# Attention heads with K/V projections interleaved into the score rounds and the softmax denominator summed on VectorE

**Profile.** One profiled execution on the slowest core, in us unless ns is written; L12 is line 12 of the kernel. 1 busy time (PEld: TensorE's weight loads), 2 busy tenths in 40 slices (PEclk: granted clock), 3 DMA queues, 4 the chain that ended last, 5 costly groups with the idle time before them and its releaser, 6 DMA issues.

```text
span 3357.3 us, 26660 instructions; the slowest of 8 cores (3343.2 to 3357.3 us)
## 1 busy us (share of the span) xinstructions
PE 2638.8 (79%) x11424; PEld 1114.8 (33%) x11424; DVE 483.8 (14%) x416; ACT 563.8 (17%) x509; POOL 157.7 (5%) x269
## 2 busy tenths in 40 slices
PE   1189776666677777677778699999999999999980
PEld 1134222222222222222223344444444444444430
DVE  4500111111100111111125600000000000000003
ACT  3311222222222222222222100000000000000001
POOL 0000000000000000000000000000000000011000
PEclk9999888888888888888887799999999999999995
DMA  4233000000000000000143344444444444555568
GB/s 119 100 75 63 7 13 13 7 13 13 13 13 13 13 13 13 13 13 7 28 81 117 76 75 76 76 77 78 76 76 76 76 77 68 75 76 70 74 107 150
DMA packets 67618, 186.30 MB, mean 55 GB/s; under 512 B 4912, under 2 KB 37680, under 8 KB 62256
## 3 DMA queue, kind: packets, MB, share of 16 engines
q0 software_dynamic: 64048, 159.43, 28.7%
q1 hardware_dynamic: 3456, 25.17, 2.5%
HBM read 302.06 MB, written 25.17 MB: 97 GB/s over the span
## 4 chain that ended last, share of the span: by engine, by line
PE 74%; ACT 9%; DVE 8%; DMA 3%; issue 3%; another core or an unknown queue 2%; ACTq 0%; DVEq 0%; POOL 0%; POOLq 0%
PE ps L588 13%; PE ps L599 13%; PE ps L645 12%; ACT abf L393 8%; PE ps L328 7%; PE ps L343 7%; PE ps L405 6%; PE ps L384 5%; PE ps L416 4%; PE ps L288 3%; DVE abf L437 3%; DVE afp L190 2%; DMA x2s<-afp 2%; ACT abf L243 1%
## 5 line engine op out<-in xcount | busy, mean ns | idle before, releaser
L645 PE MATMUL ps<-abf 128*128 128x512 bf16 x2048 | 448.4, 382 | 14.0 <-DVE abf L657 8.2
L588 PE MATMUL ps<-abf 128*128 128x512 bf16 x2048 | 457.0, 382 | 3.1 <-DVE abf L558 3.1
L599 PE MATMUL ps<-abf 128*128 128x512 bf16 x2048 | 455.5, 381 | 0.0
L384 PE MATMUL ps<-abf 128*128 128x512 bf16 x512 | 183.5, 496 | 252.7 <-ACT abf L393 252.7
L393 ACT ACTIVATE abf<-ps,afp 128x2048 bf16<-128x2048 f32 x128 | 251.8, 1967 | 469.2 <-PE ps L416 344.0
L645 PEld LDWEIGHTS ps<-abf 128*128 128x128 bf16 x2048 | 200.9, 98 | 261.5 <-issue 26.0
L588 PEld LDWEIGHTS ps<-abf 128*128 128x128 bf16 x2048 | 201.4, 98 | 248.1 <-issue 14.5
L599 PEld LDWEIGHTS ps<-abf 128*128 128x128 bf16 x2048 | 201.1, 98 | 243.9 <-issue 9.8
L328 PE MATMUL ps<-abf 128*128 128x512 bf16 x1024 | 251.3, 411 | 1.3 <-ACT abf L294 1.3
L405 PE MATMUL ps<-abf 128*1 128x512 bf16 x512 | 207.3, 578 | 36.2 <-ACT abf L393 36.2
L343 PE MATMUL ps<-abf 128*128 128x512 bf16 x1024 | 223.6, 379 | 0.0
(11 more groups left out here) (64 smaller groups left out, 1042.2 us busy)
## 6 DMA issues: line engine op xcount, KB each, us to landing
abf<-wg POOLq DMA_DIRECT2D x64, 512.0 KB, 5.2
abf<-wu POOLq DMA_DIRECT2D x64, 512.0 KB, 5.1
abf<-wd POOLq DMA_DIRECT2D x64, 512.0 KB, 5.5
afp<-xb SPq DMA_DIRECT2D x24, 1024.0 KB, 6.3
abf<-wq POOLq DMA_DIRECT2D x16, 512.0 KB, 6.2
abf<-wk POOLq DMA_DIRECT2D x16, 512.0 KB, 6.3
abf<-wv POOLq DMA_DIRECT2D x16, 512.0 KB, 6.2
abf<-wo POOLq DMA_DIRECT2D x4, 2048.0 KB, 34.4
```

The costliest lines, as they stand in the source:

```text
L384: op("t", lambda e, tc=tc, half=half, pair=pair, h=h: e.matmul(Pv(pair * 1024 + half * 512, [(1, 512)]), Bv(KSB + tc * 128, [(1, 128)]), B ...
L588: op("t", lambda e, slot=slot_g, kc=kc, half=half, gb=gb: e.matmul(Pv(gb * 512 + half * 512, [(1, 512)]), Bv(W3 + slot * 2048 + kc * 128, ...
L599: op("t", lambda e, slot=slot_u, kc=kc, half=half, ub=ub: e.matmul(Pv(ub * 512 + half * 512, [(1, 512)]), Bv(W3 + slot * 2048 + kc * 128, ...
L645: op("t", lambda e, hc=hc, qc=qc, i=i, base=base, j=j: e.matmul(Pv(qc * 512, [(1, 512)]), Bv(GMAP[hc] + qc * 128, [(1, 128)]), Bv(base + i ...
```

**Old kernel.**

| | us |
|---|---|
| time, median of 2 runs | 3551.61 (3372.48 to 3730.75) |
| the profiled execution's own time | 3358.84 |
| its span | 3357.3 |
| PE busy | 2638.8 (79%) |
| DVE busy | 483.8 (14%) |
| ACT busy | 563.8 (17%) |

**Reference program.**

```python
def attn(x, w_q, w_k, w_v, w_o):          # B=4, S=2048, D=2048, 16 heads of 128
    q = (x @ w_q.T).reshape(B, S, H, Hd)
    k = (x @ w_k.T).reshape(B, S, H, Hd)
    v = (x @ w_v.T).reshape(B, S, H, Hd)
    scores = jnp.einsum('bqhd,bkhd->bhqk', q, k) / sqrt(Hd)
    p = jax.nn.softmax(scores, axis=-1)
    return jnp.einsum('bhqk,bkhd->bqhd', p, v).reshape(B, S, D) @ w_o.T

def ffn(x, w_gate, w_up, w_down):          # hidden 8192
    return (silu(x @ w_gate.T) * (x @ w_up.T)) @ w_down.T

x = x + layernorm(attn(layernorm(x)))
x = x + layernorm(ffn(layernorm(x)))
```

**Patch.**

- The next head's K projection is issued in this head's rounds, one group of 16 matmuls in each, between the V products of the round before and the second pair of score tiles. Its V projection is issued after the last round, ahead of the broadcast. Both use banks 4 and 5; K gets two buffers in SBUF. The transposes of V follow the broadcast and use banks 0 to 3, where the score tiles go too.
- The exponential is taken per score tile (128x1024) instead of per pair.
- The matmuls with the column of ones are gone. VectorE adds the four exponential tiles of a round in bf16 (three adds) and adds the sum to an accumulator (a copy in the first round). The exponentials of the next round wait for this.
- One pair of matmuls with a 128x128 matrix of ones sums the accumulator over partitions and broadcasts at once. VectorE takes the reciprocal of the 128x1024 result and multiplies; then it copies the transposed V.

```diff
         def emit_scores_tc(tc, h=h):
...
+            w("s", tS, 16 * h + tc + 1)
+            w("s", tRd, 4 * h + r)
+            w("s", vsm, 4 * h + r)
+            op("s", lambda e, tc=tc, pair=pair: e.activation(
+                Bv(PTR + (tc % 4) * 1024, [(1, 1024)]),
+                Pv(pair * 1024, [(1, 1024)]),
+                AF.Exp, bias=Fv(ST + 17, [(1, 1)]), scale=QK), (sE, 1))
...
+        def emit_tree_round(r, h=h):
+            w("v", sE, 16 * h + 4 * (r + 1))
...
+            op("v", t1f, (vI, 1))     # WDA     = PTR[0] + PTR[1]   (128x1024 bf16)
+            op("v", t2f, (vI, 1))     # WDA+1024 = PTR[2] + PTR[3]
+            w("v", vI, vI.n)
+            op("v", t3f, (vI, 1))     # WDA = WDA + (WDA+1024)
+            w("v", vI, vI.n)
+            op("v", accf, (vsm, 1))   # RB  = WDA, or RB + WDA
+
         for r in range(4):
             emit_scores_tc(4 * r)
             emit_scores_tc(4 * r + 1)
             if r >= 1:
-                emit_round_consume(r - 1)
+                emit_pv_round(r - 1)
+            if h + 1 < H:
+                emit_kv_group("K", h + 1, r)
+                emit_kv_evac("K", h + 1, r)
             emit_scores_tc(4 * r + 2)
             emit_scores_tc(4 * r + 3)
-        emit_round_consume(3)
+            emit_tree_round(r)
+        emit_pv_round(3)
+        if h + 1 < H:
+            for g in range(4):
+                emit_kv_group("V", h + 1, g)
+                emit_kv_evac("V", h + 1, g)
+        if h + 2 < H:
+            emit_wkv(h + 2)
+        w("t", vsm, 4 * h + 4)
...
+                Pv(2048 + half * 512, [(1, 512)]),
+                Bv(ONESC, [(1, 128)]),
+                Bv(RB + half * 512, [(1, 512)]),
                 start=True, stop=True), ride)
+        if h + 1 < H:
+            emit_vt(h + 1)
+        w("v", tRB, h + 1)
...
+        op("v", lambda e: e.reciprocal(
+            Fv(T1, [(1, 1024)]), Pv(2048, [(1, 1024)])), (vRc, 1))
+        w("v", tRd, 4 * h + 4)
+        w("v", vRc, vRc.n)
         op("v", lambda e, h=h: e.tensor_tensor(
             Bv(OFM + h * 1024, [(1, 1024)]),
             Pv(3072, [(1, 1024)]),
-            Bv(RB, [(1, 1024)]), ALU.mult), (vO, 1))
+            Fv(T1, [(1, 1024)]), ALU.mult), (vO, 1))
+        if h + 1 < H:
+            emit_vt_copies(h + 1)
```

More of the change, by code:

```diff
@@ L88, in build_nc @@
     idn = nc.dram_tensor("idn", [128, 128], F32, kind="ExternalInput").ap()
-    onc = nc.dram_tensor("onc", [128, 1], F32, kind="ExternalInput").ap()
+    onc = nc.dram_tensor("onc", [128, 128], F32, kind="ExternalInput").ap()
     onr = nc.dram_tensor("onr", [1, 128], F32, kind="ExternalInput").ap()
@@ L177, in op, with w @@
             ops[e].append(g)
-    def w(e, c, v):
+    def w(e, c, v=None):
+        if v is None:
+            c, v = c
         ops[e].append(lambda eng, s=c.s, v=v: eng.wait_ge(s, v))
@@ L215, in build_nc @@
     op("g", lambda e: e.dma_start(Bv(IDENT, [(1, 128)]), idn[:, :]), (dM, 16))
-    op("g", lambda e: e.dma_start(Bv(ONESC, [(1, 1)]), onc[:, :],
-                                  allow_slow_non_contiguous=True), (dM, 16))
+    op("g", lambda e: e.dma_start(Bv(ONESC, [(1, 128)]), onc[:, :]), (dM, 16))
     op("g", lambda e: e.dma_start(Bv(ONESR, [(1, 128)], parts=1), onr[:, :]), (dM, 16))
@@ L264, in build_nc @@
     marks["A"] = {e: len(l) for e, l in ops.items()}
+    consumed_at = {}
     wslot_cnt = [0, 0, 0]
@@ L292, in build_nc @@
                     start=(kc == 0), stop=(kc == NKC - 1)), ride)
+        consumed_at[h] = (tQ, tQ.n)
         w("s", tQ, h + 1)
@@ L298, in build_nc @@
     marks["B"] = {e: len(l) for e, l in ops.items()}
-    for h in range(H):
-        m_k = 16 + 2 * h
[L301 to L304, removed]
-        else:
[L306 to L351, removed]
-        for r in range(2):
[L353 to L357, removed]
@@ new lines, in build_nc, with emit_wkv, emit_kv_group @@
+    kv_evac = {}
+    kv_mm = {}
+    vt_mm = {}
+    wk_slot = {}
+    wv_slot = {}
+    vsm = C("vSm")
+    def emit_wkv(h):
+        m_k = 16 + 2 * h
+        cons_k = consumed_at.get(m_k - 3)
+        wk_slot[h] = wdma(wk[h, :, :], m_k, cons_k)
+        m_v = 17 + 2 * h
+        cons_v = consumed_at.get(m_v - 3)
+        wv_slot[h] = wdma(wv[h, :, :], m_v, cons_v)
+    def emit_kv_group(kind, h, g):
+        slot, dwv = wk_slot[h] if kind == "K" else wv_slot[h]
+        if g == 0:
+            w("t", dW[slot], dwv)
+        if kind == "K":
+            if h == 0 and g < 2:
+                w("t", sQe, 16)
+            elif g < 2 and h >= 1:
+                w("t", kv_evac[("V", h - 1, g + 2)])
+            elif g >= 2:
+                w("t", kv_evac[("K", h, g - 2)])
+            if h >= 2 and g < 2:
+                w("t", vRc, h - 1)
+        else:
+            w("t", kv_evac[("K", h, g + 2)] if g < 2 else kv_evac[("V", h, g - 2)])
+        bank = 4 + (g % 2)
+        for kc in range(NKC):
+            ride = (tKV, 1) if kc == NKC - 1 else None
+            op("t", lambda e, slot=slot, kc=kc, g=g, bank=bank: e.matmul(
+                Pv(bank * 512, [(1, 512)]),
+                Bv(W3 + slot * 2048 + kc * 128, [(1, 128)]),
+                Bv(LN1 + kc * 2048 + g * 512, [(1, 512)]),
+                start=(kc == 0), stop=(kc == NKC - 1)), ride)
+        kv_mm[(kind, h, g)] = (tKV, tKV.n)
+        if kind == "K" and g == 3:
+            consumed_at[16 + 2 * h] = (tKV, tKV.n)
+        if kind == "V" and g == 3:
+            consumed_at[17 + 2 * h] = (tKV, tKV.n)
@@ new lines, in emit_kv_evac, with emit_vt @@
+    def emit_kv_evac(kind, h, g):
+        w("s", kv_mm[(kind, h, g)])
+        if kind == "V" and g == 0 and h >= 1:
+            w("s", vt_mm[(h - 1, 1)])
+        bank = 4 + (g % 2)
+        dst = (KSB + (h % 2) * 2048) if kind == "K" else VFM
+        op("s", lambda e, g=g, dst=dst, bank=bank: e.activation(
+            Bv(dst + g * 512, [(1, 512)]),
+            Pv(bank * 512, [(1, 512)]), AF.Copy), (sKV, 1))
+        kv_evac[(kind, h, g)] = (sKV, sKV.n)
+    def emit_vt(h):
+        for r in range(2):
+            w("t", kv_evac[("V", h, 2 * r + 1)])
+            if r == 0 and h >= 1:
+                w("t", sE, 16 * h)
@@ L361, in build_nc @@
                 op("t", lambda e, tcv=tcv, r=r, i=i: e.matmul(
-                    Pv(2048 + r * 1024 + i * 128, [(1, 128)]),
+                    Pv(r * 1024 + i * 128, [(1, 128)]),
                     Bv(VFM + tcv * 128, [(1, 128)]),
@@ L365, in build_nc, with emit_vt_copies @@
                     start=True, stop=True), ride)
-            w("v", tVt, 2 * h + r + 1)
+            vt_mm[(h, r)] = (tVt, tVt.n)
+    def emit_vt_copies(h):
+        for r in range(2):
+            w("v", vt_mm[(h, r)])
             if h >= 1 and r == 0:
@@ L370, in build_nc @@
                 Bv(VTM + r * 1024, [(1, 1024)]),
-                Pv(2048 + r * 1024, [(1, 1024)])), (vVt, 1))
+                Pv(r * 1024, [(1, 1024)])), (vVt, 1))
+    emit_wkv(0)
+    for g in range(4):
+        emit_kv_group("K", 0, g)
+        emit_kv_evac("K", 0, g)
+    for g in range(4):
+        emit_kv_group("V", 0, g)
+        emit_kv_evac("V", 0, g)
+    emit_wkv(1)
+    emit_vt(0)
+    emit_vt_copies(0)
+    for h in range(H):
         def emit_scores_tc(tc, h=h):
@@ L375, in emit_scores_tc @@
             if tc == 0:
-                w("t", sKV, 8 * h + 8)
+                w("t", kv_evac[("K", h, 3)])
+                w("t", vVt, 2 * h + 1)
             elif tc == 1:
-                if h >= 1:
-                    w("t", sE, 8 * h)
+                w("t", vVt, 2 * h + 2)
             else:
-                w("t", sE, 8 * h + tc // 2)
+                w("t", sE, 16 * h + tc - 1)
             for half in range(2):
@@ L385, in emit_scores_tc, with emit_pv_round @@
                     Pv(pair * 1024 + half * 512, [(1, 512)]),
-                    Bv(KSB + tc * 128, [(1, 128)]),
+                    Bv(KSB + (h % 2) * 2048 + tc * 128, [(1, 128)]),
                     Bv(QF + h * 1024 + half * 512, [(1, 512)]),
                     start=True, stop=True), ride)
[L389 to L399, removed]
-            if r == 0:
[L401 to L411, removed]
+            r = tc // 4
+            w("s", tS, 16 * h + tc + 1)
[5 more added lines that the diff above has]
+                AF.Exp, bias=Fv(ST + 17, [(1, 1)]), scale=QK), (sE, 1))
+        def emit_pv_round(r, h=h):
+            w("t", sE, 16 * h + 4 * (r + 1))
+            if r == 0:
+                w("t", vO, h)
             for i in range(4):
@@ L420, in emit_round_consume, with t1f, t2f, t3f @@
                         start=(r == 0 and i == 0), stop=(r == 3 and i == 3)), ride)
+        def emit_tree_round(r, h=h):
+            w("v", sE, 16 * h + 4 * (r + 1))
+            with_lp = "bf16 softmax denominator tree (rvr impact <1e-5)"
+            def t1f(e):
+                with nc.allow_low_precision(with_lp):
+                    return e.tensor_tensor(Bv(WDA, [(1, 1024)]),
```

(61 more changed lines are left out.)

**Effect.** The kernel now needs 12.3% less time.

The changed kernel takes 2954.2 us (median of 11 runs) against 3369.7 us before (median of 10); the ratio is 0.877, with a 95% interval of 0.874 to 0.880. That is 12.3% faster. Some executions of every kernel here are several per cent longer while the cores of one die or both show a lower granted clock; the ratios leave them out. The forecast was 3100 us with 2990 as its lower end: the direction was right, and the gain was about 415 us where some 260 had been forecast.

A forecast was written before the change was run, and what follows sets the result against it. A loop of adds, exponentials and K copy was to pace the rounds; a head summed to 67.7 us, taken as 70 against 88.5. Fifteen heads save 278 us, less some 20: from 3358 to about 3100 us, range 2990 to 3240.

The forecast's parts named there:

- the rounds' waits take K in: Attention heads: K's 64 matmuls move into the rounds' waits; a new round's 32 matmuls need 7.0 us at full clock.
- The strongest way to a slower kernel: Rounds: TensorE stays at half clock, a K group takes 7 us between score pairs, rounds take 14 us; about 3490 us.
- the slow case: One head with TensorE at half clock throughout the rounds: 56 + 3.4 + 28 + 10 = 97 us.
- what paces a round: Round: adds 4.9 us, then four exponentials 4.1, K copy 0.6 and waits; about 10 us at full clock.
- the half clock that had been added to every round: Rounds after the first: 10.8 us with some half clock, against about 10 us at full clock.
- first round: Round 0 of a head has no adds ahead of it: 9.5 us.
- three rounds: The rounds of a head after round 0: 3 x 10.8 us.
- last V products: The products with V after a head's fourth round: 1.7 us.
- V and the wait before the broadcast: The next head's V projection behind the rounds: 14.0 us.
- broadcast, reciprocal, multiply, copy and waits: Head's end: broadcast 0.5, then exposed 6.6 + 1.2 + 1.2 + 0.6 us, as next scores wait for V's copy.
- 2.3 us that were added for half clock: Per head: the summed 67.7 us was taken as 70, for half clock after the tail.
- the ends of the loop: First and last heads: they cost some 20 us of the 278 us that fifteen heads save.

**Why the prediction was wrong in size and right in direction.**

**The main cause of the gain.** The kernel went from 3369.7 to 2954.2 us because the score rounds of the 16 heads took in the next head's K projection and still became shorter: the K matmuls fill waits that TensorE had, and the granted clock over the four rounds of a head is 0.96 where it was 0.76. On one core a head took 88.5 us, in which K had 15.6 us to itself and the rounds 49.8 us; now the rounds with K inside take 36.7 us and the head 61.4 us. The part behind the rounds grew by 1.6 us (V projection, broadcast, reciprocal, multiply, copy: 24.7 us). Runs that took parts back show which part did it: with K back behind the rounds the kernel took 3083.8 us, with exponentials in pairs again 3043.7 us, with both 3273.0 us. So the two together are worth 319 us, and the rest of the change (denominator by adds on VectorE, one broadcast product) 2.5% of the time, some 85 us, without them; that makes the 405 us by which the two profiled executions differ. What a part is worth depends on the others: with the matmuls of the ones column put back ahead of each K group the changed kernel took 98 us more.

**That the rounds' waits take K in was right, and a run shows why they could.** The forecast said that K's 64 matmuls would move into waits. In the kernel with pairs of exponentials and K behind the rounds, TensorE waits 2.3 us twice in each round and works mostly at half clock in between: over three rounds of one head the granted clock was 0.67 and they took 30.3 us. With K inside the clock was 0.89 and they took 30.6 us. With 16 useless matmuls in each round in K's place, and K still behind, the kernel fell from 3273.0 to about 3247 us, with the same stretch at 30.7 us and 0.89. The added work was paid by one of the two waits, which it fills, and by the clock. In the changed kernel, where the exponentials are single and no wait of TensorE is above 1.03 us before the one ahead of the last V products (2.04 us), the clock in that stretch is 1.00.

**The strongest way to a slower kernel did not come.** It was that TensorE would stay at half clock in the rounds, 3490 us. In the heads of 61.44 us half clock shows only behind the reciprocal, where the first scores after 8.45 us of idle time take 2.14 us for four matmuls, and is over within the first K group. In a head of 64.8 us on the same core it lasts through that K group (5.76 us instead of 3.62) and comes back in the last V products (3.26 us instead of 1.89); the other cores have such heads too. That costs 3.3 us in such a head, which is still far from the 97 us of the slow case.

**The step that failed: what paces a round.** The prediction said that four adds "of some 1.2 us", 4.9 us in all, must end before the next exponentials, and put a round at 10 us, 10.8 with some half clock; TensorE's 32 matmuls, 7.0 us, it took to be hidden in that. The dependence on the adds is there and they were mis-sized: one takes 0.69 us and the four of a round 2.9 us, so that the adds and the two exponentials behind them end 0.8 us before they matter. What sets the round is then TensorE's way, which the prediction had summed without the waits for ScalarE: eight V products, the K group, ScalarE's copy of K, two exponentials and a score tile, 8.67 us. And the half clock that had been added to every round stayed away: the granted clock from the first V products of a head to its last is 1.00. Two runs bear this out. With the adds stretched from 2.9 to 5.1 us a round took 9.9 us, which is the 10 us of the forecast, and the kernel 3017.9 us, 64 us more. With eight matmuls put back on TensorE in each round a round took 10.6 us, 1.93 more, and the kernel 3052.5 us, 98 us more, so they did not hide. The 1.2 us had been read from a VectorE operation with one input in PSUM and one in SBUF as f32; the adds have bf16 in SBUF on all three sides. The Trainium skill, VectorE: DVE Perf Modes, section "What auto-detection actually checks", says that the engine takes its 2×_1P mode, the fastest that a two-source operation reaches, if every tensor is 16-bit with steps of one. The trace agrees, with 692 ns for 128x1024 against 1221 ns for the operation with PSUM and f32; no run here tells whether PSUM or f32 makes the difference.

**The sum, term by term.** Forecast and measured for one head of 61.44 us: first round 9.5 and 9.4 us; three rounds 32.4 and 25.6; last V products 1.7 and 1.7; V and the wait before the broadcast 14.0 and 14.8; broadcast, reciprocal, multiply, copy and waits 10.1 and 9.9; and 2.3 us that were added for half clock, where the slower heads of this core make it 2.0 in the mean. That last agreement is luck: 24 of the 28 us by which the fourteen heads exceed 61.44 stand in three heads of 67 to 70 us, which were slower for another cause (see the last section). The three rounds are 6.8 us off and all else 0.8 at most. Over the 14 heads between the first and the last reciprocal but one that is 70 against 63.4 us, 92 us. Of the 6.8 us the size of the adds is about half: with the adds at 5.1 us the shortest heads took 64.85 us, 3.4 more than 61.44. Another 2.4 us are the half clock that the forecast had put into three rounds.

**The second step that failed: the ends of the loop.** The prediction charged 20 us for them. In fact the last head has no K or V of a successor behind it: it takes 43.0 us from reciprocal to reciprocal, against 88.75 in the mean before, a gain of 45.8 us where the sum had 18.5 less 20. That is 47 us more. 258 forecast, 92 and 47 make 397 of the 405 us that the span lost.

**The range** reached down to 2990 us, 110 us below the forecast. Either error alone (92 or 47 us) would have stayed inside it; both went the same way. The size of the adds had no row of its own kind under it, and the charge of 20 us for the ends had no row at all.

**What to carry to other kernels.**

Where TensorE waits in short steps for another engine, independent matmuls put into these steps can cost nothing: they fill the waits, and here the granted clock was higher with them (0.89 instead of 0.67). Work of the next block is worth looking for beside shorter waits; K in the rounds alone brought 229 us here, the shorter exponentials alone 189, and the two together 319. When a loop has several ways through it, write down each of them and its sum: the one that was mis-sized may only hand over to the next, and the gain or loss ends there. Take an operation's price from a row with the same types and the same memories on all sides, and widen the range on the side where none exists.

**What the runs showed of the hardware that was not expected.**

- In the kernel with both parts taken back, TensorE waited 2.3 us after every burst of two to five us, and most of these bursts ran at the lower level: granted clock 0.67 over three rounds. In the changed kernel, with waits of 0.4 to 1.0 us, it was 1.00. Less work did not raise the clock: over the four rounds of a head it was 0.76 before the change, with the matmuls of the ones column, and 0.62 without them and with both parts back.
- On cores 0 and 1 of the changed kernel the granted clock was 0.80 and 0.78 from 510 to 700 us, while the others had 0.92 or 0.93. Core 1, with the longest span, shows whole K groups there at a steady 4.38 us instead of 3.62, as in the lines below, and heads of 67 to 70 us. No run here tells what caused it.

```profile
536.20 4.38 PE L335 MATMUL ps<-abf 128*128 128x512 bf16 x16
540.40 1.22 PE L405 MATMUL ps<-abf 128*128 128x512 bf16 x4
```

- Two exponentials of 128x1024 take 2.12 us together, one of 128x2048 takes 1.97 us: the split costs ScalarE only 0.15 us per pair.
- The reciprocal of f32 from PSUM takes 6.56 us for 128x1024 and 6.55 us for 1x1024: 128 partitions take no longer than one.
